# Values of the second batch made behind the first scores, and one later wait for GpSimd's bias additions

### Which function is being tuned?

```python
kv_qkv = (kv @ W_qkv).reshape(B, N_kv, 3, H, hd)       # kv: the context, (2, 77, 256)
k, v = kv_qkv[:, :, 1], kv_qkv[:, :, 2]                # heads transposed to the front
q = (layernorm(x) @ W_qkv)[..., first third]
attn = softmax(einsum('bhqd,bhkd->bhqk', q, k) * hd ** -0.5)
o = einsum('bhqk,bhkd->bhqd', attn, v)
x = x + tanh(g_xattn[0]) * (o @ W_proj + b_proj)
# then x + tanh(g_ffn[0]) * experts(layernorm(x)), and both again with layer 1's weights
```

### Which lines change?

The values of batch 1 are made by TensorE right behind the scores of tile 0, in banks 7, 6 and 5 instead of 0, 2 and 1; VectorE masks them after the softmax of tile 0 and ahead of that of tile 1. The first scores wait for batch 0's values alone. The second group of turned exponents of tile 0 (bank 5) waits until the values of batch 1 are built. GpSimd starts its four bias additions once all eight pairs are normalised.

```diff
             if L == 0:
                 pool.wait_ge(U["bproj_ready"], 2)
+                pool.wait_ge(a["ln_done"], NPAIR)
                 for g in range(4):
-                    pool.wait_ge(a["ln_done"], 2 * g + 2)
                     xg = Xt[:, 4 * g:4 * g + 4]
@@ v_banks(L, b, f)
             if L and b:
                 return 7, 1
+            if b:
+                return (6 if f else 7), 5
             return (2 if f else 0), 1
@@ VectorE, loop over pairs
-                if L == 0 and p in (2, 5):
-                    build_values(p // 4)
+                if L == 0 and p == 2:
+                    build_values(0)
@@ VectorE, loop over tiles
                 if 1 <= i <= NT:
                     divide(i - 1)
+                if L == 0 and i == 0:
+                    build_values(1)
@@ TensorE, scores(0)
-                    pe.wait_ge(a["v_built"], 1 if L else 4)
+                    pe.wait_ge(a["v_built"], nh)
@@ TensorE, turn_p(i, n)
                 reach(pe, a["p_copied"], 3 * i + n - 1)
+                if L == 0 and i == 0 and n == 1:
+                    pe.wait_ge(a["v_built"], 4)
@@ TensorE, loop over pairs
-                if L == 0 and p == 4:
-                    values(1)
@@ TensorE, loop over tiles
                 if i < NT:
                     scores(i)
+                if L == 0 and i == 0:
+                    values(1)
```

### Where does the old version spend its time?

One profiled execution on the slowest core, in us unless ns is written; L12 is line 12 of the kernel. 1 busy time (PEld: TensorE's weight loads), 2 busy tenths in 40 slices (PEclk: granted clock), 3 DMA queues, 4 the chain that ended last, 5 costly groups with the idle time before them and its releaser, 6 DMA issues.

```text
span 838.5 us, 16185 instructions
## 1 busy us (share of the span) xinstructions
PE 794.1 (95%) x5509; PEld 684.5 (82%) x5510; DVE 362.6 (43%) x937; ACT 333.2 (40%) x885; POOL 394.7 (47%) x482
## 2 busy tenths in 40 slices
PE   5789998799999999999998889999999999999997
PEld 5679997689999999999997878999677777777774
DVE  5547878555111111111111878877484222222227
ACT  2336665343333333333333335656442333333331
POOL 5411112566777777777752301111104666666610
PEclk9969999699999999999999989999999999999999
DMA  7900114555877777777753940100101222212228
GB/s 228 339 2 21 45 52 143 167 144 158 220 208 207 207 205 207 203 192 194 190 140 82 382 129 13 44 28 27 39 20 33 64 62 65 63 60 65 74 86 265
DMA packets 60133, 106.35 MB, mean 127 GB/s; under 512 B 9292, under 2 KB 49823, under 8 KB 55079
## 3 DMA queue, kind: packets, MB, share of 16 engines
q0 software_dynamic: 21312, 66.55, 29.5%
q1 hardware_dynamic: 38039, 38.79, 14.3%
q10 hardware_dynamic: 720, 0.17, 0.1%
HBM read 86.82 MB, written 18.67 MB: 126 GB/s over the span
## 4 chain that ended last, share of the span: by engine, by line
PE 85%; DVE 7%; DMA 4%; issue 2%; ACT 1%; POOL 0%; SPq 0%; DVEq 0%; POOLq 0%; ACTq 0%
PE PS L1877 17%; PE PS L1886 16%; PE PS L1961 14%; PE PS L1980 7%; PE PS L1708 7%; PE PS L1690 5%; PE PS L1731 4%; PE PS L1664 3%; PE PS L1613 3%; DMA arena<-parts 2%; PE PS L1971 2%; PE PS L1952 1%; DMA X<-in_x_dram 1%; PE PS L1589 1%; PE PS L1866 1%
## 5 line engine op out<-in xcount | busy, mean ns | idle before, releaser
L821 ACT ACTIVATE arena<-PS,arena 128x128 f32<-128x128 f32 x312 | 88.9, 368 | 177.2 <-PE PS L1877 177.1
L1877 PEld LDWEIGHTS PS<-arena,W 128*128 128x128 f32 x1248 | 147.5, 194 | 4.5 <-ACT arena L809 2.5
L1877 PE MATMUL PS<-arena,W 128*128 128x128 f32 x1248 | 148.3, 278 | 1.9 <-ACT arena L809 1.8
L1961 PE MATMUL PS<-W 128*128 (+1 forms) x440 | 148.6, 460 | 0.9 <-ACT W L849 0.9
L1886 PE MATMUL PS<-W,arena 128*128 x624 | 141.2, 379 | 0.7 <-DVE arena L1455 0.7
L1886 PEld LDWEIGHTS PS<-W,arena 128*128 128x128 f32 x624 | 115.9, 191 | 15.2 <-issue 1.1
L434 POOL TENSOR_SCALAR small<-small 128x1 f32<-128x1 f32 (+1 forms) x48 | 10.5, 219 | 219.5 <-DVE small L1078 182.3
L1455 DVE TENSOR_TENSOR arena<-PS,AW 128x256 f32<-128x256 f32 x39 | 16.6, 425 | 210.3 <-PE PS L1886 198.7
L1961 PEld LDWEIGHTS PS<-W 128*128 128x128 f32 x440 | 78.7, 190 | 28.2 <-ACT W L849 1.4
L457 POOL DMA_INDIRECT share<-shares,row_of x78 | 73.8, 946 | 25.6 <-issue 23.3
L1708 PEld LDWEIGHTS PS<-W,arena 128*128 128x128 f32 (+1 forms) x640 | 82.4, 198 | 1.6
(11 more groups left out here) (297 smaller groups left out, 1126.8 us busy)
## 6 DMA issues: line engine op xcount, KB each, us to landing
W<-in_L_ffn_w_dram SPq DMA_DIRECT2D x8, 1024.0 KB, 11.8
rows<-XN SPq DMA_DIRECT2D x32, 128.0 KB, 1.7
arena<-parts SPq DMA_DIRECT2D x16, 256.0 KB, 4.1
W<-in_L_ffn_w_gate_dram SPq DMA_DIRECT2D x8, 352.0 KB, 6.5
W<-in_L_ffn_w_up_dram SPq DMA_DIRECT2D x8, 352.0 KB, 6.7
X<-in_x_dram SPq DMA_DIRECT2D x4, 512.0 KB, 9.8
sums<-X SPq DMA_DIRECT2D x4, 512.0 KB, 3.0
X<-sums SPq DMA_DIRECT2D x4, 512.0 KB, 6.3
```

What stands on the lines that cost most here:

```text
L821: last = nc.scalar.activation(FB["HT"][:, u, 4 * s + c], PS[:, 2 * u + s, c * P:(c + 1) * P], ACT.Gelu, bias=BC[:, u, 4 * s + c:4 * s + c ...
L1877: last = nc.tensor.matmul(PS[:, 2 * u + s, c * P:(c + 1) * P], W1S[q][:, k, (4 * s + c) * P:(4 * s + c + 1) * P], FB["XT"][:, u, k], start ...
L1961: last = nc.tensor.matmul(PS[:, 2 * u + s, 0:F1], FS["XT"][:, u, k], W1a[:, bass.ds(ex * WG1 + (s * KC + k) * F1, F1)], start=k == 0, stop ...
```

### What were the times without the change?

| what | value |
|---|---|
| median of 3 runs | 837.27 us (835.0 to 844.13) |
| profiled execution: time, span | 840.49 us, 838.5 us |
| mean granted TensorE clock | 0.974 |
| TensorE busy over the span | 794.1 us (95%) |
| scores of tiles 0 to 5 start at | 46.75, 50.78, 58.82, 66.43, 71.97, 77.61 us |
| sixth pair's turn, last pair's turn start at | 31.12, 40.30 us |
| TensorE idle before the last pair's turn | 3.00 us |
| TensorE idle before the scores of tile 1 | 3.22 us |

### Faster or slower?

Run time went down by 1.4%.

| | before | after |
|---|---|---|
| median | 837.73 us (4 runs, 835.0 to 844.13) | 827.89 us (4 runs, 827.61 to 828.62) |
| profiled execution: time, span | 840.49, 838.5 us | 827.61, 825.7 us |
| granted clock, mean | 0.974 | 0.987 |
| scores of tiles 0, 1, 2, 3 start at | 46.75, 50.78, 58.82, 66.43 us | 39.05, 44.43, 49.68, 55.21 us |

The ratio is 0.9857, 95% interval [0.9822, 0.9892]: faster by 1.1 to 1.8%. The forecast was 823.5 us, 818 to 831.

The account below looks back on a forecast made before the run. TensorE was taken to set the pace, held by two stalls. First scores 11 us earlier and fourth scores at 51.9 instead of 66.43 us saved 14.5 us, kept to the end: 823.5 us, between 818 and 831.

Parts of the forecast that it names:

- Earlier first scores: Query pipeline up to tile 0's scores: they start near 35.8 us instead of 46.75, 11 us earlier.
- The values behind the first scores are nearly free: Between first and second scores: 4.5 us of values fill a 3.2 us wait; second scores near 41.1 us.
- The clock stays up: TensorE from the first scores on: granted clock stays full as idle stretches go; otherwise some 5 us are lost.
- Which wait costs the clock: TensorE around the last normalisation: 3 us of idle there, with the granted clock falling to 0.51 in 50 to 60 us.
- GpSimd's additions off the path: End of normalisation: eighth ends near 28.5 us; bias additions then run to about 38 us, off the path.
- The total up to the fourth scores: Start of tile 3's scores: near 51.9 us instead of 66.43, 14.5 us saved and kept by later stages.
- The rival: half-rate stretches at the later stage changes eat the gain: Half-rate stretch stays, two more of about 5 us each at later stage changes: 838 us; within 1% had chance 0.17.

### Why was the prediction right, and where its 4.4 us went?

The main cause of the measured outcome: the second batch's values, 4.46 us of TensorE, left the query pipeline, where VectorE waited for them, and went behind the first scores, where TensorE had waited 3.2 us for the softmax anyway; and since TensorE then has no long idle stretch there, its granted clock stays at full rate. With the values moved and GpSimd's start left as it was, the kernel took 827.23 us, the same as with the whole change (827.89 and, in a second set, 827.34), against 837.7 to 840.5 us before. In the two traces the change saves 14.3 us up to the fourth scores. By their rows this is an estimated 2.6 us for the values (4.46 in the pipeline, 1.85 behind the first scores), 4.5 us of idle time (1.5 and 3.0) and about 7 us of clock (1.7 and 5.4): half of it is the clock.

- **Earlier first scores (forecast: 11 us).** Right. From the end of the first batch's values to the first scores went from 28.14 to 17.38 us, 10.8 less: the 4.46 us of values, the idle stretches of 1.5 and 3.0 us in which TensorE waited for VectorE's last two normalisations, and about 1.7 us that the last turn and two query products took longer at the lower clock (1.12 + 4.46 us, now 0.44 + 3.47).
- **The values behind the first scores are nearly free (forecast: the second scores 5.3 us behind the first, then a 1 us wait for the masked values).** Right. The second scores came 5.4 us behind the first (44.43 and 39.05 us). At a full clock the stretch from the first to the fourth scores took 14.31 us without the values (in the kernel before with its waits filled by idle transposes) and 16.16 with them, so 4.66 us of work cost 1.85; TensorE waited 0.7 us for the masking.
- **The clock stays up (forecast: some 5 us of the gain hang on it).** Right in direction and size, for the execution that was traced. With the values made just ahead of the first scores, TensorE waited 3.2 us for the first softmax, the granted clock was 0.50 for 13.7 us from there on, and the kernel took 834.43 us, 6.5 more than with the values behind the scores; in the traces 5.2 us of this are the clock (19.46 against 14.31 us at full clock from the first to the fourth scores). With idle transposes in the waits of the kernel before, and nothing else changed, the clock stayed at 1.00 there and the stretch from the first to the fourth scores fell from 19.68 to 14.31 us; the median fell by less, from 840.5 to 836.17 us. The kernel before with only GpSimd's later start had the same 3.2 us wait and only a short fall (0.60 for one stretch of 4 us). So the price of the wait differs from one execution to another, and the mean granted clock of each execution bears this out. Of the 32 executions of the kernel before in the two later sets, 16 had 0.974 to 0.976 and took 840.46 to 843.63 us; the other 16 had 0.980 to 0.984 and took 836.09 to 839.4. The Trainium skill, "TensorE: Matmul & The Clock Gate", section "What's actually happening", has the half rate as the default, released by activity. These traces agree: in the kernel before, 3.0 and 3.2 us of idle were each followed by a clock of 0.50.
- **Which wait costs the clock.** This was read wrongly. The prediction gave the 0.51 in 50 to 60 us to the 3 us of idle ahead of the last pair's turn. The trace has 0.50 behind that idle stretch from 39.9 to 43.3 us only, then 1.00 up to 50.1 us. The 0.51 follows the second wait, behind the first scores. The forecast did not suffer, because the change removes both waits.
- **GpSimd's additions off the path.** Right, but a small part. Side by side with them the last pair's normalisation took 4.80 us, behind them 0.73; on the path that is 1.7 us once the values are moved (19.06 against 17.38 us from the first values to the first scores), and no difference that the medians resolve. Made alone in the kernel before, GpSimd's later start gave 834.35 us against 840.5: there the values in the middle had delayed that normalisation until nothing hid it. So the two halves of the change remove mostly the same stall, and their gains do not add (6.2 and 13.3 us alone, 9.8 and 11.5 together in two other sets). The Trainium skill, "SBUF — State Buffer", section "Who interferes with whom", says that tensor_scalar, the operation of the normalisation, can run in a two-port mode, and that in such a mode it and a GpSimd operation shut each other out for a whole instruction. The trace agrees: two normalising operations took 4.78 us beside additions of about 2.36 us each.
- **The total up to the fourth scores (forecast: 14.5 us saved).** From the end of the first values it is 47.82 against 33.54 us: 14.3 saved. This was the sum, and it held.
- **The rival: half-rate stretches at the later stage changes eat the gain (forecast: 838 us if so).** It did not come. Both kernels have such stretches there, and the traced one after has less of them: at the start of the expert stage 10.2 us at half rate instead of 13.7.

Two steps of the prediction were left unsaid, and in the traces they are where the 4.4 us went. The first is that everything ahead of the change would run as before. The sum was put on a start in which the first batch's values took 4.45 us. In the execution profiled after they took 6.89 us, and the stretch up to their end took 3.1 us longer (18.61 to 21.67 us); of the 14.3 us, 11.2 were left at the fourth scores. It is the clock: the products of the first values start 0.21 us apart up to 19.70 us and 0.11 us apart from there on, and the trace's first clock record, a rise to full rate, is at 19.75 us. In the kernel before that record is at 12.59 us, ahead of the first values. Run again, the changed kernel had the rise at 17.7 us and first values of 6.05 us. With ten small transposes in TensorE's earliest waits they took 4.45 us, and the fourth scores came 3.05 us earlier than in its first trace; but with the values moved alone they took 4.46 us without any transposes. So it is a matter of the execution, and no trace shows it to be a cost of the change. How the start fell in the executions without a trace is not known, so how much of it is in the medians stays open.

The second is the base of the subtraction. The saving was read from an execution of 840.49 us, one of those with the long fall of the clock, and 823.5 us is 14.5 under 838.0, a value close to the median of 837.27. Taken from the profiled execution it gives 826.0 us, 2.5 more. Against that execution the profiled one after is 12.9 us faster (827.61 us): 11.2 up to the fourth scores, and some 1.6 in the remaining 770 us. Of these, 1.0 had come by the first block of the expert stage (167.65 against 155.39 us), where the half-rate stretch was shorter, and the rest by the second layer's scores (502.58 against 489.66 us). Run again, the changed kernel had 13.7 us at half rate at the start of the experts as the kernel before had, so this gain too is one of the execution. The two misses of 2.5 and 3.1 us made the forecast too low, the 1.6 us took part of them back, and that was luck.

### What carries over to other kernels?

A block of TensorE work is placed best where TensorE waits for another engine's result that does not depend on it: 4.66 us of products cost 1.85 us behind the first scores and 4.46 us or more in the pipeline, where others waited for them. Look at what an idle stretch does to the granted clock behind it, and count that with the stretch: here a 3.2 us wait cost up to 5.4 us more in the slower work behind it. Before a saving read from a trace is put on a median, compare that execution's own time and mean granted clock with those of the other executions, and compare the stretch ahead of the change in both traces.

### What did the runs show of the hardware?

- The windows of the granted clock did not show the half rate at the start. From 16 to 18 us they read 1.00 in both kernels, while TensorE worked on 20 of the products of the first values in the kernel before and on 12 in the kernel after (the first of these lines is of before, the second of after):

```profile
16.00:18.00 2.00, 2.00 (x20) 1.00 0.54 103
16.00:18.00 2.00, 2.00 (x12) 1.00 0.38 100
```

- The first clock record of each trace is a rise, and ahead of it the windows read 1.00. Where it came before the first batch's values were made (11.0 to 12.6 us, four traces), their 40 products took 4.45 to 4.46 us. Where it came at 16.84, 17.07, 17.7 and 19.75 us, they took 5.52, 5.81, 6.05 and 6.89 us. The durations of equal groups show the rate, and the windows ahead of the first record do not.

- One kernel on one chip can have executions in two groups by the clock. The 32 executions of the kernel before described above fall half and half on mean clocks of 0.974 to 0.976 and of 0.980 to 0.984, and no time of the first group is below 840.46 us, none of the second above 839.4. The eight of the kernel after all had 0.984 to 0.987 (825.23 to 828.62 us).
